# Queries and keys from seven block products of 256 columns in place of eight of 512

**Profiler page.** The page is one execution under the profiler, slowest core; times in us unless marked ns, Lnnn a source line. Parts: engine busy times, 40 slices in busy tenths (PEclk is TensorE's granted clock), DMA queues, the critical chain, the costliest instruction groups (busy, mean ns, idle before and its releaser), DMA issues.

```text
span 1856.5 us, 53075 instructions
## 1 busy us (share of the span) xinstructions
PE 1818.7 (98%) x23568; PEld 1435.3 (77%) x23568; DVE 1316.1 (71%) x1680; ACT 785.4 (42%) x1289; POOL 256.7 (14%) x395
## 2 busy tenths in 40 slices
PE   5999999999999999999999999999999999999996
PEld 4777777777777777777777777777777777777775
DVE  3667767766767767677867677776776676776777
ACT  3444433444444444434544344443344444444433
POOL 0011111111111111111111111111111111111111
PEclk9999999999999999999999999999999999999999
DMA  7222221222212222212432122222122221222111
GB/s 171 58 58 58 64 58 42 58 64 64 58 45 60 58 58 69 59 36 64 103 86 59 41 62 60 58 64 60 39 62 66 58 58 48 57 58 64 37 43 44
DMA packets 109896, 112.81 MB, mean 61 GB/s; under 512 B 7040, under 2 KB 72576, under 8 KB 109696
## 3 DMA queue, kind: packets, MB, share of 16 engines
q1 hardware_dynamic: 109696, 109.65, 24.1%
HBM read 76.07 MB, written 33.55 MB: 59 GB/s over the span
## 4 chain that ended last, share of the span: by engine, by line
PE 97%; DMA 1%; DVE 1%; SPq 1%; ACT 1%; issue 0%; POOLq 0%; POOL 0%; DVEq 0%
PE acc L311 60%; PE acc L406 19%; PE att L353 6%; PE att L336 6%; PE att L382 5%; DMA qkT<-in_L_gnn_Wqkv 0%; DMA x_in<-in_x 0%; SPq L214 0%; ACT probsT L490 0%; PE acc L353 0%; PE acc L382 0%; PE att L416 0%; SPq L239 0%; PE acc L416 0%; DVE xT L571 0%
## 5 line engine op out<-in xcount | busy, mean ns | idle before, releaser
L476 ACT ACTIVATE qkT<-acc,bias_qkv 128x512 f32<-128x512 f32 x256 | 175.9, 688 | 674.5 <-PE acc L311 674.5
L311 PE MATMUL acc<-xT_hi,w_hi 128*128 128x512 f32 x1024 | 428.6, 419 | 19.3 <-DVE w_lo L638 17.3
L311 PE MATMUL acc<-xT_hi,w_lo 128*128 128x512 f32 x1024 | 406.8, 397 | 0.0
L311 PE MATMUL acc<-xT_lo,w_hi 128*128 128x512 f32 x1024 | 404.7, 395 | 0.0
L485 ACT ACTIVATE v_rows<-acc 64x256 f32<-64x256 f32 x512 | 193.1, 377 | 245.5 <-PE acc L311 236.8
L619 DVE TENSOR_TENSOR x_res<-acc,x_res 128x512 f32<-128x512 f32 x128 | 88.2, 689 | 237.4 <-PE acc L406 237.4
L311 PEld LDWEIGHTS acc<-xT_hi,w_hi 128*128 128x128 f32 x1024 | 192.9, 188 | 66.3 <-issue 19.8
L599 DVE TENSOR_REDUCE row_sum<-probs 128x16 f32<-128x1024 f32 x128 | 156.1, 1220 | 120.6 <-ACT probs L496 120.3
L741 POOL TENSOR_TENSOR var_eps<-mean_var,epsilon 128x1 f32<-128x1 f32 x128 | 24.2, 189 | 1540.7 <-DVE mean_var L625 1540.7
L311 PEld LDWEIGHTS acc<-xT_hi,w_lo 128*128 128x128 f32 x1024 | 193.0, 188 | 46.0
L311 PEld LDWEIGHTS acc<-xT_lo,w_hi 128*128 128x128 f32 x1024 | 193.1, 189 | 36.9
(11 more groups left out here) (57 smaller groups left out, 2241.5 us busy)
## 6 DMA issues: line engine op xcount, KB each, us to landing
x_in<-in_x SPq DMA_DIRECT2D x64, 256.0 KB, 5.5
x_res<-in_x SPq DMA_DIRECT2D x64, 256.0 KB, 2.9
hidden<-x_res SPq DMA_DIRECT2D x64, 256.0 KB, 2.1
x_in<-hidden SPq DMA_DIRECT2D x64, 256.0 KB, 5.3
x_res<-hidden SPq DMA_DIRECT2D x64, 256.0 KB, 3.0
out<-x_res SPq DMA_DIRECT2D x64, 256.0 KB, 2.1
w_raw<-in_L_gnn_Wqkv SPq DMA_DIRECT2D x16, 256.0 KB, 4.8
qkT<-in_L_gnn_Wqkv SPq DMA_DIRECT2D x8, 256.0 KB, 8.6
```

Of the source, the lines that this page charges most:

```text
L311: last = nc.tensor.matmul(acc[:, lane, :], fixed, moving, start=(kt == 0 and i == 0), stop=(kt == KT - 1 and i == 2))
L476: nc.scalar.activation(qkT[:, par, u, :], acc[:, lane, :], ACT.Identity, bias=bias_qkv[:, layer, u:u + 1]).then_inc(unit_saved[lane], 1)
```

**Starting point.**

| what | value |
|---|---|
| median of 3 runs | 1858.73 us (1858.3 to 1858.97) |
| profiled execution: its time, its span | 1858.44 us, 1856.5 us |
| granted TensorE clock, mean | 0.998 |
| TensorE matmul (PE) busy | 1818.7 us, 98% |
| weight loads (PEld) busy | 1435.3 us, 77% |
| VectorE (DVE) busy | 1316.1 us, 71% |
| ScalarE (ACT) busy | 785.4 us, 42% |
| GpSimd (POOL) busy | 256.7 us, 14%; one 128x512 addition 1290 ns |
| chain of waits that ended last: TensorE | 97%; units of L311 60%, projection L406 19%, transposes L353 6%, scores L336 6%, attention L382 5% |

**Computes.**

```python
def _L0_gnn_ref(x, Wqkv, bqkv, Wproj, bproj, adj):
    qkv = (x @ Wqkv + bqkv).reshape(b, n, 3, h, dh)
    qkv = jnp.transpose(qkv, (2, 0, 3, 1, 4))
    q, k, v = (qkv[0], qkv[1], qkv[2])
    mask = adj + jnp.eye(n, dtype=adj.dtype) > 0
    scale = 1.0 / jnp.sqrt(jnp.asarray(dh, dtype=x.dtype))
    scores = jnp.einsum('bhnd,bhmd->bhnm', q, k) * scale
    scores = jnp.where(mask[None, None], scores, jnp.finfo(scores.dtype).min)
    attn = jax.nn.softmax(scores, axis=-1)
    y = jnp.einsum('bhnm,bhmd->bhnd', attn, v)
    y = jnp.transpose(y, (0, 2, 1, 3)).reshape(b, n, e)
    return y @ Wproj + bproj
...
x = _layernorm(x + _L0_gnn_ref(x, ...), axis=-1)
x = _layernorm(x + _L1_gnn_ref(x, ...), axis=-1)
```

**Change tried.** Queries and keys of a group, a product of weights and input in blocks (two halves of the contraction, query and key, two halves of 256 tokens), come from seven block products in Winograd's form of Strassen's scheme. A round makes four 128-row blocks out of the eight of before, that is 128 columns of the query and 128 of the key for 512 tokens; it has seven products of six 128x256 matmuls, where two units of before had twenty-four of 128x512. The products run in the order A11, A12, S2, S3, S1, S4, A22. Four of them add up in one PSUM bank (the chain); ScalarE copies the running sum out after each, and VectorE makes three additions of 128x256 out of PSUM. The sums of input blocks (T1 to T4) and of weight blocks (S1 to S4) are made on GpSimd, and so are the low parts of the eight input blocks; for the first group VectorE does the input's. The values keep their twelve 128x512 matmuls a tile. Queries and keys have one buffer, whose pages are laid out one way for even groups and the other for odd ones, so that a round overwrites the pages that the slot's scores have just read. The projection shares its PSUM bank with product A12. Values lie in a ring of five. Every engine's program is unrolled; before, only TensorE's was.

The diff, cut to its core (the function `unit` and its calls are removed):

```diff
...
+A11, A12, S2, S3, S1, S4, A22 = range(7)
+B11, B21, T2, T3, T1, B22, T4, B12 = range(8)
+PRODUCTS = 7
+X_BLOCKS = 8
+PLAIN, SUMMED = (A11, A12, A22), (S2, S3, S1, S4)
...
-        xT_hi = sb("xT_hi", [P, KT, GROUP], F32R)
-        xT_lo = sb("xT_lo", [P, KT, GROUP], F32R)
-        qkT = sb("qkT", [P, 2, 8, GROUP])
+        wqk_hi = sb("wqk_hi", [P, PRODUCTS, 2, E], F32R)
+        wqk_lo = sb("wqk_lo", [P, PRODUCTS, 2, E], F32R)
+        x_sums = x_in[:].rearrange("p b f -> p (b f)").rearrange("p (c kt t) -> p c kt t", c=4, kt=2)
+        x_hi = sb("x_hi", [P, X_BLOCKS, 2, HALF], F32R)
+        x_lo = sb("x_lo", [P, X_BLOCKS, 2, HALF], F32R)
+        qk = sb("qk", [P, 2, BLK, PAIRS, P])
+        partial = sb("partial", [P, 3, HALF])
...
+        chain_bank, diff_bank, side_bank = acc[:, 0, 0:HALF], acc[:, 1, 0:HALF], acc[:, 3, 0:HALF]
...
+        def qk_page(group, m, blk, tile):
+            return qk[:, m, blk, tile, :] if group % 2 == 0 else qk[:, m, tile, blk, :]
...
+        def x_source(e):
+            if e in X_SUM_PLACE:
+                return x_sums[:, X_SUM_PLACE[e] - 1]
+            kh, half = {B11: (0, 0), B21: (1, 0), B22: (1, 1), B12: (0, 1)}[e]
+            return xT[:, 2 * kh:2 * kh + 2, half_of(half)]
...
+            def product(r, e):
+                group, j = r // PAIRS, r % PAIRS
+                layer = int(group >= STAGES)
+                if group in (0, STAGES):
+                    pe.wait_ge(w_lo_done, PRODUCTS * (BLK * layer + j) + SPLIT_PLACE[e])
+                if j == 0:
+                    pe.wait_ge(x_lo_done, X_BLOCKS * group + e + 1)
+                if e == A11:
+                    if r >= 1:
+                        pe.wait_ge(chain_saved, 4 * r)
+                    bank = chain_bank
+                elif e == A12:
+                    if r >= 1:
+                        pe.wait_ge(side_done, r)
+                    if r >= PAIRS + 2:
+                        pe.wait_ge(residual_done, r - PAIRS - 1)
+                    bank = side_bank
+                elif e == S3:
+                    if r >= 1:
+                        pe.wait_ge(diff_done, 2 * r)
+                    bank = diff_bank
+                elif e == A22:
+                    pe.wait_ge(diff_done, 2 * r + 1)
+                    bank = diff_bank
+                else:
+                    pe.wait_ge(chain_saved, 4 * r + {S2: 1, S1: 2, S4: 3}[e])
+                    bank = chain_bank
+                for kk in range(2):
+                    for i, (w, xs) in enumerate(((wqk_hi, x_hi), (wqk_hi, x_lo), (wqk_lo, x_hi))):
+                        last = nc.tensor.matmul(bank, w[:, e, kk, P * j:P * (j + 1)], xs[:, e, kk, :],
+                                                start=(e in (A11, A12, S3) and kk == 0 and i == 0),
+                                                stop=(kk == 1 and i == 2), skip_group_check=True)
+                last.then_inc({A12: side_ready, S3: diff_ready, A22: diff_ready}.get(e, chain_ready), 1)
...
+            def values(v, half):
+                group, t = v // PAIRS, v % PAIRS
...
+                e = ((B11, B21), (B12, B22))[t // 2][half]
+                for kk in range(2):
+                    for i, (xs, w) in enumerate(((x_hi, wvp_hi), (x_lo, wvp_hi), (x_hi, wvp_lo))):
+                        last = nc.tensor.matmul(acc[:, 2, :], xs[:, e, kk, P * (t % 2):P * (t % 2 + 1)],
+                                                w[:, 2 * half + kk, 0:E],
+                                                start=(half == 0 and kk == 0 and i == 0),
+                                                stop=(half == 1 and kk == 1 and i == 2))
+                if half == 1:
+                    last.then_inc(v_ready, 1)
...
+            def slot(k, p):
+                pair = PAIRS * k + p
+                r = round_of(k, p)
+                within, behind = v_tiles(k, p)
+                group = PAIRS * (k if k == LAST else k + 1)
+                scores(k, p)
+                if r is not None:
+                    for e in range(S1):
+                        product(r, e)
+                if pair > 0:
+                    transpose_probs(pair - 1, k)
+                if r is not None:
+                    product(r, S1)
+                if r is not None and within:
+                    values(group + within[0], 0)
+                    product(r, S4)
+                if pair > 0:
+                    attend(pair - 1, k)
+                if r is not None and within:
+                    values(group + within[0], 1)
+                elif r is not None:
+                    product(r, S4)
...
+                if r is not None:
+                    product(r, A22)
+                if pair > 0:
+                    project(pair - 1)
...
+            def save_chain(r, step):
+                group, j = r // PAIRS, r % PAIRS
+                layer = int(group >= STAGES)
+                act.wait_ge(chain_ready, 4 * r + step + 1)
+                if r >= 1 and step < 3:
+                    if step == 0:
+                        act.wait_ge(side_done, r)
+                    else:
+                        act.wait_ge(diff_done, 2 * r if step == 1 else 2 * r - 1)
+                m = 1 if step in (1, 2) else 0
+                bias = bias_qkv[:, layer, BLK * m + j:BLK * m + j + 1]
+                if step < 3:
+                    nc.scalar.activation(partial[:, step, :], chain_bank, ACT.Identity,
+                                         bias=bias).then_inc(chain_saved, 1)
+                else:
+                    nc.scalar.activation(qk_pages(group, 0, j, 1), pages_of(chain_bank), ACT.Identity,
+                                         bias=bias).then_inc(chain_saved, 1)
...
+            def slot(k, p):
+                pair = PAIRS * k + p
+                r = round_of(k, p)
+                within, behind = v_tiles(k, p)
+                group = PAIRS * (k if k == LAST else k + 1)
+                next_x = p == 3 and k < LAST - 1
...
+                if r is not None:
+                    save_chain(r, 0)
+                if next_x:
+                    split_x(k + 2, (B11, B21))
+                if r is not None:
+                    save_chain(r, 1)
+                if next_x:
+                    split_x(k + 2, (T2, T3))
+                if pair > 0:
+                    save_probsT(pair - 1, k)
+                if r is not None:
+                    save_chain(r, 2)
...
+                if next_x:
+                    split_x(k + 2, (T1,))
+                if r is not None and within:
+                    save_chain(r, 3)
+                if pair > 0:
+                    split_y(pair - 1, k)
+                if r is not None and not within:
+                    save_chain(r, 3)
...
+            def add_side(r):
+                group, j = r // PAIRS, r % PAIRS
+                dve.wait_ge(side_ready, r + 1)
+                dve.wait_ge(chain_saved, 4 * r + 1)
+                nc.vector.tensor_tensor(qk_pages(group, 0, j, 0), pages_of(side_bank), pages_of(partial[:, 0, :]),
+                                        ALU.add).then_inc(side_done, 1)
...
+            def add_diff(r, half):
+                group, j = r // PAIRS, r % PAIRS
+                dve.wait_ge(diff_ready, 2 * r + 2 - half)
+                dve.wait_ge(chain_saved, 4 * r + 3)
+                nc.vector.tensor_tensor(qk_pages(group, 1, j, half), pages_of(diff_bank),
+                                        pages_of(partial[:, 1 + half, :]), ALU.add).then_inc(diff_done, 1)
...
+            def slot(k, p):
+                pair = PAIRS * k + p
+                r = round_of(k, p)
+                next_x = k < LAST - 1
+                shift_scores(pair)
...
+                if r is not None:
+                    add_side(r)
...
+                if pair >= 2:
+                    normalise(pair - 2)
+                if r is not None:
+                    add_diff(r, 1)
...
+                if r is not None:
+                    add_diff(r, 0)
...
+                if next_x and p < 2:
+                    transpose_x(k + 2, (2 * p, 2 * p + 1))
+                if pair > 0:
+                    residual(pair - 1)
...
+            def sum_x(group):
+                pool.wait_ge(xT_ready, KT * (group + 1))
+                for e, left, right in ((T1, B12, B11), (T2, B22, T1), (T3, B22, B12), (T4, B21, T2)):
+                    if e in (T2, T4):
+                        pool.wait_ge(x_sum_done, 4 * group + X_SUM_PLACE[e] - (1 if e == T2 else 2))
+                    nc.gpsimd.tensor_tensor(x_source(e), x_source(left), x_source(right), ALU.subtract).then_inc(x_sum_done, 1)
...
+            def split_x(group, blocks):
+                for e in blocks:
+                    pool.wait_ge(x_hi_done, X_BLOCKS * group + e + 1)
+                    nc.gpsimd.tensor_tensor(x_lo[:, e], x_source(e), x_hi[:, e].bitcast(F32),
+                                            ALU.subtract).then_inc(x_lo_done, 1)
...
+            def slot(k, p):
```

(210 more changed lines are left out.)

695 lines of the change are left out of this document (358 added, 337 removed).

**After the run.** New time over old: 0.9846, so faster.

The changed kernel takes 1830.62 us (median of 4; 1829.52 to 1832.4) where the kernel before takes 1858.85 us on the same chip: a ratio of 0.9846, with a 95% interval of 0.9829 to 0.9863. It is 28 us faster; the forecast was 66 us.

A forecast was written before the change was run, and what follows sets the result against it. The prediction took TensorE to bound the kernel, with 97% of the chain of waits. From 1859 us it took 88 us for cheaper query and key matmuls and added 22 us of stalls: 1793 us, between 1758 and 1840.

The forecast's parts named there:

- The forecast's gain, 88 us less 22 us of stalls: Whole kernel: 88 us saved on TensorE's query and key matmuls, 22 us lost to ScalarE stalls, 1859 to 1793 us.
- TensorE bounds the kernel and a 256-column matmul costs half: TensorE carries 97% of the chain of waits; the matmul interval scales with columns, from 0.233 to 0.117 us.
- The fixed part that would have put the time at 1918 us: Rival on TensorE's interval: 0.144 us at 256 columns, 0.46 us more a slot; chance of slower 0.12.
- The forecast's milder case, a fixed 0.02 us: TensorE's matmul interval keeps a fixed 0.02 us of 0.233: 0.128 us, gain 0.21 us a slot, 27 us; no own chance.
- 0.69 us less in each slot: Query and key matmuls on TensorE: 4.90 us for 5.59 us in each of 128 slots.
- The term of 88 us: TensorE's query and key matmuls over all 128 slots: 0.69 us less in each, 88 us in all.
- 22 us of stalls spread over the slots, from ScalarE's copies of the chain: ScalarE's chain copies: a few tenths of a microsecond of stalls in some slots, about 22 us in all.
- not 0.4: VectorE in each slot: some 0.4 us net extra work on top of 10.3 us, in under 14 us.
- Nothing lost at start and end: Start and end of the kernel: no time counted as lost there.

**Why the prediction was right in its direction and wrong in its size.**

The main cause of the faster time is shown: TensorE bounds the steady slots, and a round's seven products of 256 columns take less of it than the two units of 512 columns did, which are the work of eight such products. A steady slot (from one masking of scores on VectorE to the next) fell from 14.13 to 13.61 us, 66 us over 128 slots. With one product issued twice in each round, so eight for seven, the slot took 14.36 us and the kernel 1917.94 us, against 1858.85 us before the change: without the product left out the restructured kernel would be slower by 59 us. The 66 us become 28 because 37 us are given back outside the steady slots, mostly at the start and at the change of layers. The forecast's gain, 88 us less 22 us of stalls, was 66 us as well; that the steady slots alone gave as much is chance.

- **TensorE bounds the kernel and a 256-column matmul costs half: right.** The forecast took 0.117 us from half the step of 512 columns; the stream's step is 0.119 us. The fixed part that would have put the time at 1918 us is not there: 0.119 is 0.002 us over the half. (The forecast's milder case, a fixed 0.02 us, was worked out wrong: it gives 0.1265 us and a gain of some 36 us, not 0.128 and 27.)
- **0.69 us less in each slot: mis-sized, 0.52 us.** 42 times 0.002 us is 0.1 us, and the first matmul of the third product came 0.10 us late, since the chain's bank had first to be copied by ScalarE. With the fourth product issued ahead of it that seam went and the slot fell to 13.55 us. The term of 88 us was 66 us.
- **22 us of stalls spread over the slots, from ScalarE's copies of the chain: wrong in place.** In the steady slots TensorE's list of waits is empty, and the slot's time leaves room for none beyond the 0.10 us; VectorE got 1.3 us more work a slot (171 us over 128) and not 0.4, since the subtraction in the softmax and the last step of the layer norm became 0.46 and 0.31 us longer, and it cost nothing there.
- **Nothing lost at start and end: the step that failed, with the change of layers, which the forecast did not look at.** VectorE's first masking started at 73.49 us and not 60.69: 12.8 us. The twelve slots around the change of layers took 183.07 us, 16.4 us more over steady slots than before. Slower progress in the first eight slots and the last seven costs some 7 us more (0.14 and -0.09 us gained a slot where steady ones gain 0.52).
- **What the start consists of.** The four rounds of the first group run there one behind the other. The first lasts 13.33 us for 5.0 us of matmuls: TensorE waits 3.17 us for the sum of input blocks that the third product takes, which VectorE has to make, and of which ScalarE then makes the high part and VectorE the low part; and up to 27.7 us its matmuls start every 0.21 us and not every 0.119 (the kernel before had such a slow stretch too, up to 20.4 us). The later rounds take 7.0 us, as the products wait in turn for ScalarE and VectorE with no attention between them. Tiles of values, with one PSUM bank, wait for ScalarE (0.93 and 1.73 us). One bias product, 3.4 us from its start to the next one's (62.77 to 66.20), moved there from the change of layers. Cutting all of the work on the weight blocks to one column in 128 brought the first masking forward by 4.3 us only, to 69.17 us; the first round still lasted 11.43 us and the later ones 6.42. Transposing the next group's input sooner made it 3 us worse. How these pieces add up was not measured one by one, and no run moved the first group's input sums.
- **What the change of layers consists of.** One slot took 21.74 us, 8.1 us over a steady one. TensorE waited there 1.88 us for VectorE's addition to queries and keys and 3.73 us for the low part of the attention output, and behind the first wait its granted clock was 0.50 for 10 us, which made the projection 2.5 us longer. The second wait goes back to ScalarE, which waited 5.89 us for two sums of weight blocks that stood in GpSimd's queue behind four low parts of the input. With the sums put first that slot took 17.71 us at the full clock; the clock then fell in the next one, which took 1.2 us more. Less work on the weights by sums, by low parts, or by all three kinds at once took 5.5, 6.1 and 7.1 us of 19.7 away, so these do not add up like separate costs. 12.65 us stay even then, 4.5 us of them in that slot and 8.0 us in the five slots behind it (7.6 us in the changed kernel). Those five are read from the trace alone: two have no tile of values and yet take 14.81 and 13.28 us, and the two tiles left over make the next three 15.13, 16.48 and 15.99 us long.

Why such a slot does not get shorter by its 2.8 us of values is seen near the end, where three slots have no values either, and no weights are made. They take 12.49 us (scores from 1735.38 to 1747.87), 1.1 us less than 13.61. TensorE has two waits there that a steady slot does not have:

```profile
1741.55 0.85 PE L508 MATMUL att<-probsT,v_rows 64*32 64x64 f32 x64 [0.50 <-ACT probsT L705]
1744.86 0.50 PE L529 MATMUL acc<-wvp_hi,yT_hi 128*128 128x512 f32 x1 [0.83 <-DVE yT_lo L915]
```

The kernel with one product issued twice has the same three slots with 0.71 us more of matmuls in each. They take 13.20 us there (1821.57 to 1834.77), and the two waits are the same:

```profile
1828.45 0.85 PE L509 MATMUL att<-probsT,v_rows 64*32 64x64 f32 x64 [0.50 <-ACT probsT L706]
1831.76 0.50 PE L530 MATMUL acc<-wvp_hi,yT_hi 128*128 128x512 f32 x1 [0.83 <-DVE yT_lo L916]
```

So no other engine sets a pace of its own in these slots: VectorE is busy for 9.82 of the 12.49 us, and work added to TensorE shows in full. The values fill TensorE's time while ScalarE and VectorE prepare its next step; without them 1.33 us of waits lie open. The other 0.35 us of the 1.68 us not saved were not traced.

**What to carry to other kernels.**

A cheaper product is paid for where it is prepared: before trusting steps saved in the steady slots, write down what the first group and each change of weights must do, and through how many engines in turn. Work moved to an idle engine still has a place in that engine's queue; look at what stands ahead of it in the busiest slot, not at the engine's mean share (46% here, and it held ScalarE for 5.9 us). Work left out of a slot may have been covering a hand-off to another engine: 2.8 us of values fewer saved 1.1 us here. And a wait can cost more than its length: behind one of 1.88 us the granted clock was halved for 10 us.

**What the runs showed of the hardware.**

VectorE and GpSimd held each other up. The timeline of one slot of the changed kernel, GpSimd's low parts in the first fence and VectorE's operations in the second:

```profile
713.36 3.52 POOL L1111 TENSOR_TENSOR x_lo<-xT,x_hi 128x512 fp32r<-128x512 f32 x2
```

```profile
713.64 2.08 DVE L898 TENSOR_TENSOR probs<-probs,row_max 128x1024 f32<-128x1024 f32 x1
715.98 1.19 DVE L936 TENSOR_SCALAR x_res<-x_res,mean_var,rstd 128x512 f32<-128x512 f32 x1
```

The subtraction with both inputs in SBUF took 2.08 us, and 1.23 us in slots in which GpSimd makes no low parts; reductions (1.22 us) and additions out of PSUM (0.41 us) did not change. If the subtraction waits for the end of the first low part (713.36 + 1.29) and then runs for 1.23 us, it ends at 715.88 us, 0.16 us after the 715.72 us of the row; and two low parts take 3.52 us and not 2.6. The Trainium skill ("SBUF — State Buffer", Who interferes with whom) says that VectorE's instructions with two SBUF inputs and GpSimd's reads share a port pair that one of them holds for a whole instruction. The trace agrees, on both sides, to the 0.16 us. It cost nothing in the steady slots, where TensorE is the bound. In the slot of 21.74 us it stands ahead of a wait:

```profile
882.09 3.48 DVE L854 TENSOR_TENSOR wqk_lo<-w_raw,wqk_hi 128x256 fp32r<-128x256 f32 x3
```

Three low parts of weight blocks took 3.48 us beside GpSimd's low parts of the input, where one takes 0.41 us by itself, and the addition for which TensorE waited 1.88 us came behind them in VectorE's queue. How much of that wait they are was not measured.
